# Self attention on one core: the scores of the first two tiles formed in the half before, while the last heads are turned

**Trace summary.** One profiled execution on the slowest core, in us unless ns is written; L12 is line 12 of the kernel. 1 busy time (PEld: TensorE's weight loads), 2 busy tenths in 40 slices (PEclk: granted clock), 3 DMA queues, 4 the chain that ended last, 5 costly groups with the idle time before them and its releaser, 6 DMA issues. The chain is left out here.

```text
span 1734.7 us, 41166 instructions
## 1 busy us (share of the span) xinstructions
PE 1579.9 (91%) x16490; PEld 1206.3 (70%) x16490; DVE 1215.9 (70%) x2401; ACT 788.9 (45%) x1856; POOL 611.3 (35%) x525
## 2 busy tenths in 40 slices
PE   6888989999998989999999788999989789999998
PEld 3444467545576679999998555666668678589897
DVE  4577778981077468888882447777679678578787
ACT  1222742121043444444443337788738623566664
POOL 1340200000020066666654305686548644103110
PEclk8997999999999999999999899999999889999999
DMA  9992049601032585655645845455300000001001
GB/s 289 316 322 87 1 162 213 133 31 44 0 128 74 164 285 192 222 198 191 224 159 151 241 137 186 152 162 163 111 25 1 15 22 10 13 4 41 25 7 49
DMA packets 143212, 214.84 MB, mean 124 GB/s; under 512 B 38128, under 2 KB 116528, under 8 KB 137136
## 3 DMA queue, kind: packets, MB, share of 16 engines
q1 hardware_dynamic: 106848, 104.06, 20.9%
q0 software_dynamic: 10368, 58.47, 10.1%
q10 hardware_dynamic: 25808, 49.68, 9.0%
HBM read 164.91 MB, written 47.25 MB: 122 GB/s over the span
## 5 line engine op out<-in xcount | busy, mean ns | idle before, releaser
L2045 DVE TENSOR_TENSOR f_hL<-f_hr,f_hH 128x512 fp32r<-128x512 f32 x92 | 140.9, 1587 | 43.0 <-ACT f_hH L1902 43.0
L321 PE MATMUL ps<-kv_ctx,kv_w 128*128 128x257 f32 x512 | 133.2, 395 | 20.3 <-PEq L1743 9.7
L2193 POOL TENSOR_TENSOR a_pr<-a_pr,a_inv 128x1028 f32<-128x1028 f32 x64 | 121.6, 1900 | 72.9 <-DVE a_inv L2319 72.6
L325 PE MATMUL ps<-kv_w,kv_ctx 128*128 128x256 f32 x512 | 126.5, 391 | 13.5 <-ACT kv_kv L345 13.5
L111 PE MATMUL ps<-f_xTH,f_w1H 128*128 128x256 f32 x368 | 106.5, 289 | 18.0 <-issue 15.7
L321 PEld LDWEIGHTS ps<-kv_ctx,kv_w 128*128 128x128 f32 x512 | 94.2, 196 | 40.9 <-issue 17.7
L325 PEld LDWEIGHTS ps<-kv_w,kv_ctx 128*128 128x128 f32 x512 | 96.0, 194 | 35.2 <-ACT kv_kv L345 21.8
L2287 ACT ACTIVATE a_pr<-ps,a_neg 128x257 f32<-128x257 f32 x256 | 117.7, 477 | 0.1
L1556 POOL TENSOR_TENSOR b0m_pm<-b_dr,b_gates 128x256 f32<-128x256 f32 x16 | 13.2, 830 | 286.8 <-SPq L1520 257.8
L3164 DVE SCALAR_TENSOR_TENSOR x<-ps,g_gate,x 128x256 f32<-128x256 f32 x256 | 105.2, 477 | 0.0
L112 PE MATMUL ps<-f_xTL,f_w1H 128*128 128x256 f32 x368 | 104.7, 284 | 0.0
(11 more groups left out here) (420 smaller groups left out, 4536.2 us busy)
## 6 DMA issues: line engine op xcount, KB each, us to landing
a_kv<-kv SPq DMA_DIRECT2D x64, 513.0 KB, 3.5
kv<-kv_kv ACTq DMA_DIRECT2D x53, 513.0 KB, 5.6
a_ctxT<-in_ctxT SPq DMA_DIRECT2D x32, 514.0 KB, 7.9
a_ctxR<-in_ctx SPq DMA_DIRECT2D x32, 512.0 KB
kv_ctx<-in_ctxT ACTq DMA_DIRECT2D x61, 257.0 KB, 3.3
outs<-f_yo SPq DMA_DIRECT2D x23, 256.0 KB, 2.4
kv<-f_kv ACTq DMA_DIRECT2D x5, 513.0 KB, 9.2
gw_raw<-in_L_ffn_upT SPq DMA_DIRECT2D x20, 128.0 KB, 2.1
```

The source lines that it names most:

```text
L321: done = e.matmul(out[:, 0:NK], self.w[:, 0, c, cols(part)], ctx[:, c, :], start=(c == 0), stop=(c == DC - 1))
L325: done = e.matmul(out[:, cols(t, D)], ctx[:, c, cols(t)], self.w[:, 1, c, :], start=(c == 0), stop=(c == DC - 1))
L2045: e.tensor_tensor(h[1][:, j % 2, 2 * q:2 * q + 2, :], hr[:, q, :, :], h[0][:, j % 2, 2 * q:2 * q + 2, :].bitcast(F32), ALU.subtract).then_ ...
L2193: e.tensor_tensor(pr[:, b % 3, :, :], pr[:, b % 3, :, :], inv[:, b % 2, :].unsqueeze(2).to_broadcast([P, HG, NK]), ALU.mult).then_inc(*p_p ...
```

**Starting point.**

| what | value |
|---|---|
| time, median of three | 1749.09 us |
| profiled execution, own time | 1736.75 us |
| its span | 1734.7 us |
| TensorE busy | 1579.9 us, 91% |
| VectorE, ScalarE, GpSimd busy | 70%, 45%, 35% |
| small score matmuls (line 2696) | 2048, from 1378.5 to 1468.4 us |
| granted clock of TensorE, 1370 to 1374 us | 0.91 |
| the same, 1374 to 1378.5 us | 0.50 |
| the same, 1378.5 to 1390 us | 0.50 |

**Computes.**

```python
q = _rms_norm((x @ Wq.T).reshape(b, l, H, DH), q_norm_w)
k = _rms_norm((x @ Wk.T).reshape(b, l, KV, DH), k_norm_w)
v = (x @ Wv.T).reshape(b, l, KV, DH)
...                                  # rotation of all rows but the first
scores = jnp.einsum('bhqd,bhkd->bhqk', q, k)
attn = jax.nn.softmax(scores, axis=-1)
out = jnp.einsum('bhqk,bhkd->bhqd', attn, v)
return out.transpose(0, 2, 1, 3).reshape(B, S, H * dk) @ Wo.T
```

**Modification.** The score matmuls, the two VectorE passes behind them and GpSimd's `factors` become functions that both blocks can call. The scores of tile 0 are formed in turn 16 of the first block's loop, ahead of the turning of tile 14, and those of tile 1 in turn 17, ahead of the turning of tile 15. VectorE takes the maximum of tile 0 off ahead of the last reciprocals, and that of tile 1 after its last work in the block. GpSimd multiplies tile 0 by the inverse norms at the end of the first block. In the second block the three engines leave these steps out, and GpSimd's order is otherwise the same: `probs(0)`, `factors(1)`, `probs(1)` and so on. The array `sc` is laid over the first slot of the squares, `sq`, which so stays allocated in the second block.

```diff
+        sq, mx = sb("sq", [P, 2, HT, W]), sb("mx", [P, 2, 2, 8])
+        sc = sq[:, 0, 0:HQ, :].rearrange("p (s r h) (j k) -> p s r (h j) k", s=2, r=2, k=L)
...
+        def scores_of(e, t):
+            for c in range(8):
+                for r in range(2):
+                    rows = slice(W * r, W * r + W)
+                    for b in range(BT):
+                        own, at = slice(L * b, L * b + L), cols(BT * t + b, L)
+                        done = e.matmul(score_banks(t)[own, r, L * c:L * c + L], qkT[rows, c, at],
+                                        qkT[rows, 8 + c // 4, at], start=True, stop=True)
+            done.then_inc(*t_S.up())
+
+        def below_maximum(e, t):
+            s = t % 2
+            view = score_banks(t).rearrange("p r (c k) -> p r c k", k=L)
+            e.wait_ge(*t_S.at(t + 1))
+            e.tensor_reduce(mx[:, s, :, :], view, AX.X, ALU.max).then_inc(*v_mx.up())
+            e.wait_ge(*v_mx.at(t + 1))
+            e.tensor_tensor(sc[:, s, :, :, :], view, mx[:, s, :, :].unsqueeze(3).to_broadcast([P, 2, 8, L]),
+                            ALU.subtract).then_inc(*v_sb.up())
...
@@ TensorE, first block
+                        if t >= NT:
+
+                            n = t - NT
+                            e.wait_ge(*a_T.at(n + 1))
+                            e.wait_ge(*v_r.at(3 * (NT - 1) + 1 + 2 * n))
+                            e.wait_ge(*a_c.at(3 * (NT - 1) + 1 + 2 * n))
+                            scores_of(e, n)
                         if t >= 2:
                             turn_heads(t - 2)
@@ GpSimd, first block
                         output_weights(t)
+                    factors(e, 0)
@@ VectorE, first block
+                        if t == NT:
+                            e.wait_ge(*v_ss.at(NT - 1))
+                            below_maximum(e, 0)
                         if t:
                             inverses(t - 1)
...
+                    below_maximum(e, 1)
@@ TensorE, second block
-                    if t < NT:
+                    if 2 <= t < NT:
                         scores(t)
@@ GpSimd, second block
-                factors(0)
                 for t in range(NT):
                     probs(t)
                     if t + 1 < NT:
-                        factors(t + 1)
+                        factors(e, t + 1)
```

More of the change, by code:

```diff
@@ L2458, in self_attention, with score_banks, factors @@
         rq = sb("rq", [P, NT, HQ])
+        sq, mx = sb("sq", [P, 2, HT, W]), sb("mx", [P, 2, 2, 8])
+        sc = sq[:, 0, 0:HQ, :].rearrange("p (s r h) (j k) -> p s r (h j) k", s=2, r=2, k=L)
+        t_S = Y.sig("pe", "S")
+        v_mx, v_sb = Y.sigs_of("dve", "mx sb")
+        p_rq = Y.sig("pool", "rq")
         ld_o = Y.sig("dma", "wo")
         p_wo = Y.sig("pool", "wo")
+        def score_banks(t):
+            return K.ps[:, 2 * (t % 2):2 * (t % 2) + 2, 0:256]
+        def scores_of(e, t):
[15 more added lines that the diff above has]
+                            ALU.subtract).then_inc(*v_sb.up())
+        def factors(e, t):
+            s = t % 2
+            e.wait_ge(*v_sb.at(t + 1))
+            e.tensor_tensor(sc[:, s, :, :, :], sc[:, s, :, :, :], rq[:, t, :].rearrange("p (c r) -> p r c", r=2).unsqueeze(
+                3).to_broadcast([P, 2, 8, L]), ALU.mult).then_inc(*p_rq.up())
         with Layer(K, "sq") as Z:
@@ L2465, in self_attention @@
             xns = [Z.sb(f"xn{n}", [P, 4, DC, P], F32R) for n in "HL"]
-            sq = Z.sb("sq", [P, 2, HT, W])
             ta, tb = (Z.sb(n, [P, HT, W]) for n in ("ta", "tb"))
@@ L2662, in _ @@
                             sums(t)
+                    below_maximum(e, 1)
         K.next.Y.close()
         K.second = SecondWeights(K)
-        sc, pt, pn = (sb(n, [P, 2, 2, 8, L]) for n in ("sc", "pt", "pn"))
-        mx, tot = (sb(n, [P, 2, 2, 8]) for n in ("mx", "tot"))
+        pt, pn = (sb(n, [P, 2, 2, 8, L]) for n in ("pt", "pn"))
+        tot = sb("tot", [P, 2, 2, 8])
         oTs = [sb(f"oT{n}", [P, 2, 8, P], F32R) for n in "HL"]
-        t_S, t_O, t_W = Y.sigs_of("pe", "S O W")
+        t_O, t_W = Y.sigs_of("pe", "O W")
         a_ex, a_o = Y.sigs_of("act", "ex o")
-        v_mx, v_sb, v_su, v_iv, v_pt, v_o, v_x = Y.sigs_of("dve", "mx sb su iv pt o x")
-        p_rq, p_pn = Y.sigs_of("pool", "rq pn")
+        v_su, v_iv, v_pt, v_o, v_x = Y.sigs_of("dve", "su iv pt o x")
+        p_pn = Y.sig("pool", "pn")
         def flat(t, s):
@@ L2690, in scores @@
                         e.wait_ge(*v_x.at(t - 3))
[L2691 to L2698, removed]
+                    scores_of(e, t)
                 def weigh(t):
@@ L2748, in _ @@
             def _(e):
[L2749 to L2753, removed]
                 def probs(t):
@@ L2813, in exponents @@
                 def exponents(t):
[L2814 to L2822, removed]
+                    e.wait_ge(*p_pn.at(t - 1))
+                    below_maximum(e, t)
                 for t in range(NT + 3):
```

**After the run.**

| | before | after |
|---|---|---|
| median of 18 runs | 1750.72 us | 1746.49 us |
| lowest to highest | 1747.02 to 1759.18 us | 1736.24 to 1753.56 us |
| span of the profiled execution | 1734.7 us | 1744.9 us |

A forecast was written before the change was run, and what follows sets the result against it. The prediction took latency, not an engine, to bound the kernel where the change acts. Its terms, 2.92 + 1.09 = 4.0 us, gave 1745.1 us, range 1741.0 to 1748.3.

The forecast's parts named there:

- The chain ahead of the first exponent: Second block's start: tile 0's exponent can follow ScalarE's table load directly, without the 2.92 us idle; gain 2.92 us.
- The clock: First block's end: with the waits half filled TensorE's clock holds, last ten transposes take 1.28 us, not 2.37; gain 1.09 us.
- What was added and should hide: First block's end: score sets of 1.28 us fit waits of 2.37; reciprocals about 1 us later, without delaying ScalarE's keys.
- The way to the other side: First block: score sets meet issue gaps, turnings start up to 1 us late each, clock falls; about 1750 us, no separate chance.
- The sum: Both blocks: 2.92 us from the exponent's earlier start plus 1.09 us from the transposes, 4.0 us in all.
- the shift: Second block: the tiles behind follow the same chain, so the 2.92 us earlier start should stay to the end.
- the later clocks: Second block: later granted clocks may move the time a us or two either way; not counted in the 4.0 us.

**Why the prediction was right, and what it left open.**

**The cause of the gain.** The changed kernel took 1746.49 us against 1750.72, a ratio of 0.996 (0.9944 to 0.9975). All distances here are from one point near the end of the self attention's first block, the start of TensorE's ten transposes of tile 13. In the second block TensorE can do little but scores until the chain of tile 0 (maximum taken off, inverse norms, exponent, sum, transpose) lets it weigh the first values, and from there on it is busy for most of the time (84.87 of 97.21 us before). The change lets ScalarE's first exponent start 4.0 us sooner, at 11.46 us and not 15.45, and the first weighing with it, at 15.02 us and not 19.03. When six idle exponents (3.94 us) were put ahead of it in the changed kernel, it started at 15.44 us, and tile 5, a third of the way through the block, came 3.75 us later than the mean of the three traces with the gain (two of the changed kernel, and one with GpSimd's multiplication put back, which starts its first exponent as early). VectorE's last statistics of the stage came at 117.1 us, where those three had 110.0 to 112.9 and two traces of the kernel before 116.2 and 118.8. Of the 4.0 us, 1.1 are TensorE's clock at the end of the first block and 2.9 the steps that no longer stand between table load and exponent.

**The chain ahead of the first exponent.** The prediction took ScalarE's 2.92 us of idle time behind its table load, at the start of the second block, as the gain, since only the load would be left. Measured: the exponent stood 4.20 us behind the start of the load before and 1.29 after, 2.91 us gained. The load of 1.28 us agrees with the Trainium skill, ScalarE: Activation LUTs, What ACT_TABLE_LOAD costs, which states about 1283 ns. The same section adds a drain of about 1380 ns to each switch; here ScalarE was idle for 0.27 us ahead of the load and the exponent started 1.29 us behind the load's start, so no such drain lay on this path, and the measurement decides.

**The clock.** The prediction said that 256 small matmuls in two waits of 2.37 us would hold TensorE's clock, and the last ten transposes of the first block would take 1.28 us and not 2.37: 1.09 us. Measured: 1.28 us, granted clock 1.00 from the transposes of tile 13 to the table load and not 0.77, and the table load 1.08 us sooner. The same matmuls put into the kernel before with their results thrown away moved the load by 1.07 us, so it is their presence and not what they compute. This is as the Trainium skill has it, TensorE: Matmul & The Clock Gate, Part 1: The HAM clock gate: throttled is the default state, and activity lifts it.

**What was added and should hide.** The prediction had VectorE's last reciprocals about 1 us later, and ScalarE not touched by it. Measured: 0.90 us later, and the keys' scaling 6.13 us behind the transposes of tile 13 in both kernels. The two sets of scores took 1.29 and 1.36 us, and the transposes behind each still waited 1.16 and 1.08 us for ScalarE, not for them.

**The way to the other side.** The prediction's rival was that TensorE would stall inside the two sets at issue (idle time in which it waits for nothing that the profile shows), start the transposes late and use up the gain. That did not come: each set ran in one piece. With the two sets added to the kernel before as filler, one such stall of 0.25 us came inside the second set and one of 0.70 us stands ahead of the last transposes, which still started as early as in the changed kernel, 7.3 us behind the transposes of tile 13.

**The size.** The sum, 4.0 us, is the shift of the first exponent, and the difference of the medians was 4.2. But the ratios ask for more: 0.996 is 7 us, a second timing of the same kernel gave 0.9947 (0.9924 to 0.997), and 4.0 us would be 0.9977, just outside both intervals. The prediction let the shift pass to the end one for one, with the later clocks good for "a us or two either way". It passed so up to tile 4, whose probabilities VectorE turns (transposes) at 41.6 and 42.0 us in two traces of the kernel before and at 37.4 to 38.1 us in three traces with the gain. Then came one of the later clocks: the output projection of tile 2 took 4.63 and 4.47 us at a mean granted clock of 0.63 and 0.66 before, and 3.14 us at 1.00 after. So tile 5 is 5.5 us sooner on average (48.8 and 49.0 us against 43.1 to 43.8), which would be a ratio of 0.9969, inside both intervals. The kernel with the exponent held back has this clock too, and its tile 5 stands at 47.2 us, 1.8 us sooner than before: 0.9990, inside its interval (0.9968, 0.9943 to 0.9993). That the sum of 4.0 us met the difference of the medians so closely is in part luck, since the 1.5 us of this clock stood in the sum at nothing, with a us or two either way beside it. Why the clock stays up there is open; with the matmuls alone moved, and VectorE's passes left in the second block, it fell as before (4.38 us, 0.67).

Behind tile 5 the traces don't separate: from there to the turning of the last tile the three with the gain took 57.5 to 60.8 us, the two of the kernel before 58.8 and 61.1, the one with the exponent held back 61.35. The timings scatter too. The kernel before timed against itself gave 0.9981 (0.9954 to 1.0009), and two kernels in between came out lower than their traces say: with the moved scores as filler only, tile 5 was 0.3 us sooner and the ratio 0.9974; with only the matmuls moved it was 2.45 us sooner and the ratio 0.9961. In one session the medians do stand in the order of the first exponent, 1741.68 us before, 1738.84 with the filler, 1736.56 with the matmuls moved, 1734.89 with all; the steps between them, 2.8, 2.3 and 1.7 us, are larger than those of the first exponent, 1.3, 1.4 and 1.3 us, and that stays open.

**What part of the change did nothing.** With GpSimd's multiplication of tile 0 by the inverse norms put back into the second block, the first exponent started at 11.47 us as with it moved: its 1.06 us run beside the table load. With VectorE's passes back as well it started at 12.80 us. The prediction counted the three steps as one chain and did not say that the last link was free to stay.

**What to carry to other kernels.**

Where one stage ends in waits and the next begins with a chain that crosses engines, work of the next stage put into the waits can pay twice: it shortens the chain and, as here, can keep TensorE's clock up for what ends the first stage. Move a chain's links only until something else is what the next engine waits for, here a table load of 1.28 us. For a gain of a quarter per cent in a long program, compare distances inside the stage over several traces: here two traces of one kernel agreed within 0.02 us up to the point that the change sets, while whole spans of one kernel differed by 16 us.

**What the runs showed of the hardware.**

- Up to the last residual ahead of the self attention, in work that no kernel here changes, eight traces took from 1273.8 to 1296.7 us; behind the last statistics of the self attention all took 251.2 to 252.0 us. So most of the scatter of the spans (1729.1 to 1757.6 us) comes from the first part.
- The clock was held across the end of the first block only. In the changed kernel TensorE then idles for 6.46 us until the first weighing, with a mean granted clock of 0.66 over the last 4.85 us of it, and the first weighing takes 1.16 us in both kernels where later ones take 0.69.
- The score matmuls' idle time at issue was 23.6 and 25.2 us in two traces of the kernel before, and 15.9 and 15.7 us in two of the changed kernel, with two of 16 sets moved to the other block. With the sets added to the first block as filler and the second block unchanged, the second block's set of tile 1 shows a gap of 2.45 us; the two moved sets of the changed kernel show none. Why the gaps come where they do was not tried.
- Near the start of the second block the clock fell or held with the kernel, not with the trace: over the 24 matmuls of the output projection of tile 2 it was 0.63 to 0.67 in four traces (4.38 to 4.63 us) and 1.00 in four others (3.13 to 3.14 us), all four of which had VectorE's two passes moved.
